# Column sums of the softmax over the partitions: one POOL all-reduce per head in place of four matmuls with ones

**Profiler page.** The page is one execution under the profiler, slowest core; times in us unless marked ns, Lnnn a source line. Parts: engine busy times, 40 slices in busy tenths (PEclk is TensorE's granted clock), DMA queues, the critical chain, the costliest instruction groups (busy, mean ns, idle before and its releaser), DMA issues. The chain is left out here.

```text
span 2919.3 us, 44138 instructions
## 1 busy us (share of the span) xinstructions
PE 2750.4 (94%) x12784; PEld 2269.6 (78%) x12784; DVE 2387.0 (82%) x3690; ACT 1392.2 (48%) x2326; POOL 812.1 (28%) x758
## 2 busy tenths in 40 slices
PE   8999999999999999999999999999979999688880
PEld 6888888888888888888888888888857888576670
DVE  5888888888888888888888888888887777588784
ACT  4554555555555555555555555555532111156553
POOL 2212212221121221222221111111101334588881
PEclk9999999999999999999999999999998999899995
DMA  3111111031111112111111110110015122256766
GB/s 112 36 37 36 32 40 36 29 97 40 32 32 36 36 32 74 56 35 36 36 33 39 57 61 29 32 32 29 22 47 189 62 69 72 71 169 182 212 190 237
DMA packets 217201, 199.71 MB, mean 68 GB/s; under 512 B 18684, under 2 KB 166220, under 8 KB 217152
## 3 DMA queue, kind: packets, MB, share of 16 engines
q1 hardware_dynamic: 198592, 179.50, 19.6%
q0 software_dynamic: 14336, 11.23, 2.1%
q10 hardware_dynamic: 4224, 8.39, 0.8%
HBM read 164.75 MB, written 44.21 MB: 72 GB/s over the span
## 5 line engine op out<-in xcount | busy, mean ns | idle before, releaser
L540 PE MATMUL p_g<-xt,w_sb 128*128 (+1 forms) x4608 | 1108.7, 390 | 10.2 <-DVE xt L505 10.1
L359 ACT ACTIVATE y_even<-p_s,neg_max 128x1024 f32<-128x1024 f32 x512 | 572.7, 1119 | 941.1 <-DVE neg_max L415 941.0
L540 PEld LDWEIGHTS p_g<-xt,w_sb 128*128 128x128 f32 x4608 | 866.5, 188 | 190.6 <-DVE xt L505 10.7
L415 DVE TENSOR_REDUCE neg_max<-p_s 128x1 f32<-128x1024 f32 x512 | 626.1, 1223 | 289.5 <-PE p_s L555 285.4
L555 PE MATMUL p_s<-qk 128*128 128x512 f32 x3072 | 779.7, 389 | 7.3 <-ACT y_even L359 7.3
L555 PEld LDWEIGHTS p_s<-qk 128*128 128x128 f32 x3072 | 576.2, 188 | 129.1 <-ACT y_even L359 6.5
L265 POOL TENSOR_TENSOR w_sb<-w_raw,w_sb 128x512 fp32r<-128x512 f32 x192 | 257.4, 1341 | 1268.5 <-ACT w_sb L313 1268.5
L430 DVE SCALAR_TENSOR_TENSOR colsum<-y_even,inv,colsum 128x1024 f32<-128x1024 f32 x448 | 579.7, 1294 | 18.5
L578 PE MATMUL p_o<-wo_sb,val 128*128 128x512 f32 x1536 | 374.1, 393 | 3.6 <-DVE val L458 3.2
L578 PEld LDWEIGHTS p_o<-wo_sb,val 128*128 128x128 f32 x1536 | 287.9, 189 | 70.2 <-DVE y_sb L465 5.5
L270 POOL TENSOR_TENSOR wo_sb<-wo_raw,wo_sb 128x512 fp32r<-128x512 f32 x64 | 94.5, 1477 | 418.7 <-ACT wo_sb L319 418.7
(11 more groups left out here) (152 smaller groups left out, 2750.3 us busy)
## 6 DMA issues: line engine op xcount, KB each, us to landing
w_raw<-in_w_qkv SPq DMA_DIRECT2D x192, 256.0 KB, 2.8
wo_raw<-in_w_o SPq DMA_DIRECT2D x64, 256.0 KB, 2.8
raw<-in_w_gate SPq DMA_DIRECT2D x32, 512.0 KB, 5.0
raw<-in_w_up SPq DMA_DIRECT2D x32, 512.0 KB, 7.3
raw<-in_w_down SPq DMA_DIRECT2D x32, 512.0 KB, 3.5
y_sb<-in_x SPq DMA_DIRECT2D x32, 256.0 KB, 3.6
y_rows<-y_sb SPq DMA_DIRECT2D x32, 256.0 KB, 2.1
acc_rows<-ab SPq DMA_DIRECT2D x8, 1024.0 KB
```

What stands on the lines that cost most here:

```text
L359: act.activation(ex[:, t % 2], p_s[:, t % 2], ACT.Exp, bias=neg_max[:, t % 2], accum_out=rowsum[:, t % 2]).then_inc(act_e, 1)
L415: dve.tensor_reduce(neg_max[:, t % 2], p_s[:, t % 2], AX_X, ALU.max, negate=True)\
L540: ins = pe.matmul(p_g[:, g % 2], w_sb[:, a, r, c], xt_part(batch_par, b, c, half * NB, NB), start=(c == 0 and (a, b) == PASSES[0]), stop=( ...
```

**Old kernel.**

| | us |
|---|---|
| time, median of 3 runs (lowest to highest) | 2920.04 (2919.04 to 2922.18) |
| the profiled execution: its own time | 2920.83 |
| the profiled execution: its span | 2919.3 |
| TensorE busy with matmuls | 2750.4 (94%) |
| DVE busy | 2387.0 (82%) |
| ACT busy | 1392.2 (48%) |
| POOL busy | 812.1 (28%) |

**Computes.**

```python
x: (4, 1024, 512); 16 heads of 128
qkv = jnp.einsum('bsh,hf->bsf', x, w_qkv)          # q, k, v per head
scores = jnp.einsum('bhqd,bhkd->bhqk', q, k) / jnp.sqrt(jnp.float32(D_HEAD))
probs = jax.nn.softmax(scores, axis=-1)
values = jnp.einsum('bhqk,bhkd->bhkd', probs, v)   # = v times the sum of probs over q
out = jnp.einsum('bsf,fh->bsh', values, w_o)
x = _layernorm(x + out, axis=-1)
x = _layernorm(x + _moe_forward(x, ...), axis=-1)
```

**Change tried.** The split of `colsum` (an ACT copy and a DVE subtraction per head), the four matmuls with ones and the two multiplications out of PSUM are gone. In their place POOL issues one `partition_all_reduce` of 128 x 1024 per head, which leaves the sum over the partitions on every partition of `spread`, and DVE multiplies `v` with it in one instruction from SBUF, at t = 4 of the next head and no longer at t = 3. `colsum` has two buffers, so the next head can start its own while the all-reduce reads. Since `p_o` no longer holds column sums, TensorE's waits for that are gone, and each output product waits for the addition two tiles before it. Behind the last head, the low part of the last but one and the statistics of the first norm are placed ahead of the multiplication with `v`.

```diff
-        colsum = sb("colsum", [P, S])
-        cs = sb("cs", [P, 2, S], F32R)
+        colsum = sb("colsum", [P, 2, S])
+        spread = sb("spread", [P, S])
+        idle = sb("cs_idle", [P, 2])
...
+            def spread_sums(m, par):
+
+                on_pool.wait_ge(pool_k, m + 1)
+                on_pool.wait_ge(dve_v, m)
+                on_pool.wait_ge(dve_p, T * (m + 1))
+                pool.tensor_tensor(idle[:, 1:2], idle[:, 0:1], idle[:, 0:1], ALU.mult).then_inc(pool_k, 1)
+                pool.partition_all_reduce(spread[:], colsum[:, par], P, bass.bass_isa.ReduceOp.add).then_inc(pool_cs, 1)
+
             def pair(i, more_x=True):
                 for s in range(2):
                     n = 2 * i + s
+                    if not (is_first(i) and s == 0):
+                        spread_sums(n - 1, 1 - s)
                     if s == 0 and not is_first(i):
                         lo_wo(n - 2, 0)
...
-            def hi_cs(m):
-                on_act.wait_ge(dve_p, T * (m + 1))
-                on_act.wait_ge(pe_cs, 2 * m)
-                act.copy(cs[:, HI], colsum[:]).then_inc(act_cs, 1)
...
                 if t == 0:
-                    on_dve.wait_ge(act_cs, n)
-                    on_dve.wait_ge(dve_cs, n)
-                    dve.tensor_scalar(colsum[:], ex[:, 0], inv[:, 0], None, ALU.mult).then_inc(dve_p, 1)
+                    on_dve.wait_ge(pool_cs, n - 1)
+                    dve.tensor_scalar(colsum[:, par], ex[:, 0], inv[:, 0], None, ALU.mult).then_inc(dve_p, 1)
...
-            def lo_cs(m):
-                on_dve.wait_ge(act_cs, m + 1)
-                dve.tensor_tensor(cs[:, LO], colsum[:], rounded(cs[:, HI]), ALU.subtract).then_inc(dve_cs, 1)
-
             def times_v(m, par):
                 on_dve.wait_ge(act_g, G * (m + 1))
                 on_dve.wait_ge(act_val, m - 1)
                 on_dve.wait_ge(dve_val, m - 1)
-                for half in range(2):
-                    at = slice(half * NB, half * NB + NB)
-                    on_dve.wait_ge(pe_cs, 2 * m + half + 1)
-                    dve.tensor_tensor(val[:, par, at], v_sb[:, par, at], p_o[:, half], ALU.mult)\
-                        .then_inc(dve_v, 1)
+                on_dve.wait_ge(pool_cs, m + 1)
+                dve.tensor_tensor(val[:, par], v_sb[:, par], spread[:], ALU.mult).then_inc(dve_v, 1)
...
-                        if t == 1 and not (is_first(i) and s == 0):
-                            lo_cs(n - 1)
-                        if t == 3 and not (is_first(i) and s == 0):
+                        if t == 4 and not (is_first(i) and s == 0):
                             times_v(n - 1, 1 - s)
...
-            lo_cs(M - 1)
-            times_v(M - 1, 1)
             lo_val(M - 2, 0)
-            lo_val(M - 1, 1)
             norm1.turn(dve, 0)
             norm1.read(dve, 0, 0)
+            times_v(M - 1, 1)
+            lo_val(M - 1, 1)
...
-            def spread(m):
-
-                on_pe.wait_ge(dve_cs, m + 1)
-                for half in range(HALVES):
-                    at = slice(half * NB, half * NB + NB)
-                    for part in (HI, LO):
-                        ins = pe.matmul(p_o[:, half], ones[:], cs[:, part, at],
-                                        start=(part == HI), stop=(part == LO))
-                    ins.then_inc(pe_cs, 1)
...
-                if j % 4 >= 2:
-                    on_pe.wait_ge(dve_y, T * (i - 1) + j - 1)
+                on_pe.wait_ge(dve_y, T * (i - 1) + j - 1)
...
-                        if t == 2 and not (is_first(i) and s == 0):
-
-                            if not is_first(i):
-                                on_pe.wait_ge(dve_y, T * (i - 1) if s == 0 else T * (i - 1) + 4)
-                            spread(n - 1)
                         if t >= 6 and not is_first(i):
-                            if t == 6:
-                                on_pe.wait_ge(dve_v, 2 * n)
```

More of the change, by code:

```diff
@@ L78, in attention @@
         val2 = sb("val2", [P, 2, 2, S], F32R)
-        ones_f = sb("ones_f", [P, P])
-        ones = sb("ones", [P, P], F32R)
         neg_max = sb("neg_max", [P, 2, 1])
@@ L105, in attention @@
         pe_g = sem("pe_g")
-        pe_cs = sem("pe_cs")
         pe_o = sem("pe_o")
@@ L109, in attention @@
         act_g = sem("act_g")
-        act_cs = sem("act_cs")
         act_val = sem("act_val")
@@ L118, in attention @@
         dve_g = sem("dve_g")
-        dve_cs = sem("dve_cs")
         dve_v = sem("dve_v")
@@ L122, in attention @@
         dve_y = sem("dve_y")
-        dve_1 = sem("dve_1")
         pool_w = sem("pool_w")
@@ L126, in attention @@
         pool_x = sem("pool_x")
+        pool_cs = sem("pool_cs")
+        pool_k = sem("pool_k")
         def rounded(tile):
@@ L295, in pair @@
                         lo_w(n + 2, V)
+            pool.memset(idle[:], 0.0).then_inc(pool_k, 1)
             for m in range(2):
@@ L300, in _ @@
             pairs(pool, pair)
+            spread_sums(M - 1, 1)
             lo_wo(M - 2, 0)
@@ L336, in hi_g @@
                     if g == 4:
-                        on_act.wait_ge(dve_v, 2 * (m - 1))
+                        on_act.wait_ge(dve_v, m - 1)
                     act.copy(v_sb[:, par, at], p_g[:, g % 2]).then_inc(act_g, 1)
@@ L343, in hi_g @@
                                    scale=SCALE if r == Q else 1.0).then_inc(act_g, 1)
-            def hi_cs(m):
-                on_act.wait_ge(dve_p, T * (m + 1))
-                on_act.wait_ge(pe_cs, 2 * m)
-                act.copy(cs[:, HI], colsum[:]).then_inc(act_cs, 1)
             def hi_val(m, r, i):
-                on_act.wait_ge(dve_v, 2 * (m + 1))
+                on_act.wait_ge(dve_v, m + 1)
                 on_act.wait_ge(pe_o, T * (i - 1))
@@ L368, in pair @@
                             hi_g(n + 1, 1 - s, t - 1)
-                        if t == 1 and not (is_first(i) and s == 0):
-                            hi_cs(n - 1)
                         if s == 0 and not is_first(i):
@@ L400, in _ @@
             pairs(act, pair)
-            hi_cs(M - 1)
             hi_wo(M - 2, 0, PAIRS)
@@ L416, in max_tile, with add_tile @@
                     .then_inc(dve_m, 1)
-            def add_tile(n, t):
+            def add_tile(n, t, par):
                 tau = n * T + t
@@ L424, in add_tile @@
                 if t == 0:
-                    on_dve.wait_ge(act_cs, n)
-                    on_dve.wait_ge(dve_cs, n)
-                    dve.tensor_scalar(colsum[:], ex[:, 0], inv[:, 0], None, ALU.mult).then_inc(dve_p, 1)
+                    on_dve.wait_ge(pool_cs, n - 1)
+                    dve.tensor_scalar(colsum[:, par], ex[:, 0], inv[:, 0], None, ALU.mult).then_inc(dve_p, 1)
                 else:
                     on_dve.wait_ge(dve_p, tau)
-                    dve.scalar_tensor_tensor(out=colsum[:], in0=ex[:, t % 2], scalar=inv[:, t % 2],
-                                             in1=colsum[:], op0=ALU.mult, op1=ALU.add).then_inc(dve_p, 1)
+                    dve.scalar_tensor_tensor(out=colsum[:, par], in0=ex[:, t % 2], scalar=inv[:, t % 2],
+                                             in1=colsum[:, par], op0=ALU.mult, op1=ALU.add).then_inc(dve_p, 1)
             def lo_g(m, par, g):
@@ L483, in pair @@
                         if t == 0 and not (is_first(i) and s == 0):
-                            add_tile(n - 1, T - 1)
+                            add_tile(n - 1, T - 1, 1 - s)
                         if 1 <= t <= 4 and project:
                             lo_g(n + 1, 1 - s, t - 1)
-                        if t == 1 and not (is_first(i) and s == 0):
-                            lo_cs(n - 1)
-                        if t == 3 and not (is_first(i) and s == 0):
+                        if t == 4 and not (is_first(i) and s == 0):
                             times_v(n - 1, 1 - s)
@@ L496, in pair @@
                         if t >= 1:
[L497 to L501, removed]
+                            add_tile(n, t - 1, s)
             for k in range(T):
@@ L509, in _ @@
             pairs(dve, pair)
-            add_tile(M - 1, T - 1)
+            add_tile(M - 1, T - 1, 1)
             add_y(PAIRS - 1, 6)
             add_y(PAIRS - 1, 7)
-            lo_cs(M - 1)
-            times_v(M - 1, 1)
             lo_val(M - 2, 0)
-            lo_val(M - 1, 1)
             norm1.turn(dve, 0)
             norm1.read(dve, 0, 0)
+            times_v(M - 1, 1)
+            lo_val(M - 1, 1)
             for j in range(T):
@@ L607, in _ @@
                 project(0, 0, g, 0)
-            pe.wait_ge(dve_1, 2)
             pair(0)
@@ L614, in _ @@
             pair(PAIRS - 1)
-            pe.wait_ge(dve_y, T * (PAIRS - 1))
-            spread(M - 1)
-            pe.wait_ge(dve_v, 2 * M)
             for j in range(T):
-                if j in (4, 5):
-                    pe.wait_ge(dve_y, T * (PAIRS - 1) + j - 1)
                 out_tile(PAIRS, j)
```

**Forecast.** TensorE was taken to bound the attention: 2920 - 57 (matmuls with ones) + 6 (end stretch) = 2869 us, and 2868 for a little less waiting at p_o. The range was 2858 to 3060 us.

**Effect.** The edit cost 5.3% of the run time.

| | before | after |
|---|---|---|
| time, median (lowest to highest), us | 2920.57 (2919.04 to 2922.49), 8 runs | 3071.63 (3068.9 to 3088.63), 8 runs |
| the profiled execution: its span, us | 2919.3 | 3066.2 |
| TensorE busy, us | 2750.4 | 2761.1 |
| DVE busy, us | 2387.0 | 2539.9 |
| POOL busy, us | 812.1 | 1298.6 |

The change makes the kernel slower: the ratio is 1.0532, with a 95% interval of 1.051 to 1.0553, and the medians differ by 151 us. 2868 us was forecast.

The account below looks back on a forecast made before the run.

Parts of the forecast that it names:

- TensorE bounds the attention, and the four matmuls with ones cost 57 us there: Attention stream, 79 to 2050 us: TensorE sets the pace; dropping a 0.90 us block for each of 63 heads saves 57 us.
- The all-reduce is back in time: Each head: an all-reduce guessed at 10 to 15 us finishes before DVE's multiplication at t = 4.
- POOL has room, since it was busy for only 384 of 1971 us: Attention, 79 to 2050 us: POOL, busy for only 384 us, has about 15.7 us per head for the all-reduce.
- a window of 15.7 us: Each head: from last tile in colsum (1033.0) to DVE's multiplication (1049.6), less the 0.9 us shorter stream.
- The all-reduce shuts DVE out of SBUF: Attention: the POOL instruction may block DVE, suspected from a usually 1.2 us subtraction taking 2.08; slower overall had chance 0.39.
- the prediction's two ways to a slower kernel: Attention: the POOL instruction lasts longer, or shuts DVE out of SBUF; slower overall had chance 0.39.
- The end stretch grows by 6 us: Behind the last head nothing hides the all-reduce; at 13 us it makes some 8 us grow by about 6.
- 3060 us as the price of the bad case: Attention: a 20 us all-reduce, 4 us past the window, costs TensorE some 3 us per head, 63 x 3 = 189.

**Why the prediction was wrong.**

The main cause of the measured outcome: the all-reduce takes POOL away from its other work for 19.5 us per head, and of these only 6.1 us are the instruction. On average 6.1 us pass before it and 7.1 us behind it, until POOL runs an ordinary subtraction again. The low part of w_o, which POOL makes behind the all-reduce, is therefore ready only 25.5 us after the head's last tile is in `colsum`, and TensorE, which sets the pace, stands still for it once in every pair of heads and then runs for some microseconds at a lower granted clock. With an all-reduce over only 128 of the 1024 columns (the other sums left out) the low part of w_o is ready after 19.9 us, TensorE waits only 3.5 us in all for it, and the kernel takes 2924.06 us. With ten all-reduces of a single column behind that one, so that the low part is ready after the same 25.5 us as with the full all-reduce but DVE is for the most part left alone, it takes 3077.4 us, as the changed kernel does (3071.63 us). With a plain POOL copy in place of the all-reduce, which leaves the sum over the partitions out, the time is 2882.86 us.

Point by point:

- **TensorE bounds the attention, and the four matmuls with ones cost 57 us there.** Right in kind, somewhat large in size. With the plain copy the attention's stream was 47 us shorter and the whole kernel 37 us. In the stream weight loads waited 7 us for additions to y; in the end stretch and behind it some 8 us more were lost (30.3 us from the last maximum to the last addition to y where it had been 25.6, and 3 us in the rest).
- **The all-reduce is back in time.** Right. 10 to 15 us were guessed; from its carrier (the tiny instruction in front of it, which runs as soon as `colsum` is complete) to the sums on all partitions it is 12.1 us (1018.77 to 1030.91), and the multiplication at t = 4 started at 1036.56 without a wait. In the whole kernel DVE waited for the sums for 10.7 us.
- **POOL has room, since it was busy for only 384 of 1971 us.** This is the step that failed. The prediction reckoned a window of 15.7 us for the result of the all-reduce alone, and none for the subtractions that stand behind it in POOL's order; its sum had no term for them. But the low part of w_o has a date too. In the kernel with the small calls TensorE came for it some 21.4 us after the carrier (an estimate: ready at 25.5, less a mean wait of 111.5 / 27 = 4.1 us); with 16 memsets in place of the all-reduce the same working gives 27.1 - 160.6 / 28 = 21.4 us as well. An instruction of 6 us, two gaps (13 us together) and three subtractions (5 to 6 us together) do not fit before that date. When the all-reduce was cut to 128 columns, both gaps stayed, but the second low part was ready after 19.9 us and TensorE hardly waited for it.
- **The all-reduce shuts DVE out of SBUF.** This was one of the prediction's two ways to a slower kernel, and the mechanism exists. DVE instructions with two SBUF inputs that started under the all-reduce took 4.50 and 4.28 us in place of 1.2 to 1.3. With POOL's subtractions for the weights left out, so that little but this remains, the kernel took 2994.96 us, 112 us more than with the plain copy. But it does not add to the first cause: where DVE also holds TensorE up, the wait for w_o is shorter (63.4 us in 29 waits with the full all-reduce, 120.9 in 29 with the small calls, both from 79 to 2150 us). By the same estimate as above TensorE came for the low part of w_o only 23.3 us after the carrier with the full all-reduce (25.5 - 63.4 / 29), 2 us later than with the small calls, so DVE's delay hides a part of POOL's. With the wait for w_o alone taken out, the time fell by 56 us only, to 3015.2 us, near the level of the second cause.
- **The end stretch grows by 6 us.** Too small. From the last maximum to the last addition to y it grew by 16.2 us. There too the subtractions for w_o came behind the all-reduce: the last `val` was ready at 2304.2 us, the low part of w_o at 2310.1, and TensorE stood still until then, for 24.3 us.
- **3060 us as the price of the bad case.** That the number is near the measured 3071.63 us is luck: it was worked out for an all-reduce of 20 us that comes too late for DVE's multiplication, and that did not happen. The range ended below the measured time.

The waits themselves do not account for the whole loss. In the profile of the changed kernel TensorE's two new waits come to 108 us from 79 to 2150 us. The loss of clock is visible behind them: 0.68 granted in the 5 us behind a wait of 3.00 us, and 12 matmuls in 4.48 us where 2.88 are usual. From 79 to 2050 us the granted clock was 0.98 and not 1.00. There TensorE was idle for 106 us, and its matmul records average 234.2 ns (1865.03 us for 7964) where with the plain copy they average 228.2 (1969.65 us for 8632). That makes some 48 us more for the same matmuls, an estimate, since a few records can be missing: about two thirds of what this stretch loses against the plain copy are waiting, and one third slower matmuls.

Thirteen all-reduces in a row had one gap before and one behind, so the gaps come with the change between an ordinary POOL instruction and an all-reduce. The Trainium skill, GPSIMD Engine Reference, section 2.1 Instruction dispatch, tells of a load of instruction memory of about 6 us at the first call of a freshly loaded POOL kernel. The trace agrees in size, with some 5.9 us before most all-reduces, but here it is paid before each of the 64 and not before the first alone, and some 7 us more follow at each return. That this is the loading of code was not shown.

With 16 memsets on POOL in place of the all-reduce the additions to `colsum` stayed at 1323 ns on average; with the all-reduce they rose to 1660. The Trainium skill, SBUF — State Buffer, section Who interferes with whom, says that a DVE instruction with two SBUF inputs contends with a POOL instruction that reads SBUF and not with one that only writes it. The two averages agree with that. The Trainium skill, on the same page (SBUF — State Buffer), section Summary: rules for kernel authors, says that, where such a DVE instruction meets a POOL instruction that reads SBUF, the second of the two to issue is fully blocked until the first finishes. That does not hold for the all-reduce: the DVE instruction that started at 1065.18 ended at 1069.46, so with its own 1.28 us taken off it was let in 4.3 us after the all-reduce's start at 1063.85, and not at its end, after 6.13.

What stays open: what the lost clock is worth by itself, since no run held the clock; what makes DVE late with the all-reduce over 128 columns, which is 41 us slower than the copy though TensorE hardly waits for w_o; and the 7.7 us by which the kernel behind the attention was longer. In that last part TensorE's 3312 matmuls were busy for 598.3 us after and 591.3 before, at a granted clock of 0.88 and 0.89; no run shows why.

**What to carry to other kernels.**

Before an engine with much idle time gets a new instruction, look up by when each of the other instructions on it has to be done. The idle share says nothing of that: one long instruction makes what stands behind it in the program late, as the subtractions for w_o here. For POOL count, beside the duration of a special instruction, what passes before it and until the next ordinary one; if it must be used, bunch such calls and keep work that another engine waits for out of their way. Two causes that stall the same engine at different places of one period can hide each other, so taking one away shows less than it costs alone.

**What the runs showed of the hardware.**

- A POOL all-reduce over 128 partitions took 6.13 us for 1024 columns, 1.09 us for 128 and 0.46 us for one.
- In most heads 5.7 to 6.2 us passed between an ordinary POOL instruction and an all-reduce (up to 8.9 us in a few), and 6.7 to 7.5 us between an all-reduce and the next ordinary instruction, for 1024 columns as for 128. Twelve small all-reduces in a row took 6.89 us together, so hardly more than 0.1 us lay between them, and around a plain copy there was no gap.
- DVE instructions with two SBUF inputs that started under the all-reduce ended, less their usual 1.2 to 1.3 us, 4.3 to 4.4 us after the all-reduce's start in 58 of 61 cases of the changed kernel, before its end at 6.13 us.
